# A six-layer transformer block: the first pass's two input loads are parted, and the warping stage runs on VectorE with its seam copies on ScalarE, unrolled

## The edit

In pass A the load step fetches x0T alone and stands behind the value projection, the last reader of x0T. A new fetch step, at the end of `before_core`, loads x0 with a semaphore of its own, for which the residual add waits. ORDER for pass A has one more digit for each stream.

In the warping stage GpSimd keeps only four memsets. Its two code instructions for each chunk stand on VectorE, behind the two comparisons. Both copies across the halves (the seam, and the answer of the walk back) stand on ScalarE, joined to VectorE by semaphores. The square roots are taken slot by slot, six slots ahead, between the seam copies. The three loops are unrolled.

```diff
--- before.py
+++ after.py
@@ -166,7 +166,7 @@
 def entry(phase, s):
 
     if phase == "A":
-        return before_core("A1", s) + core("A1", s) + after_core("A1", s) + [("store", "A1", s)]
+        return before_core("A1", s) + [("fetch", "A", s)] + core("A1", s) + after_core("A1", s) + [("store", "A1", s)]
     if phase == "B":
         q2, k2, v2, *rest2 = before_core("A2", s)
         return ([k2, v2, ("xT", "B", s), q2] + rest2 + core("A2", s) + after_core("A2", s) + mlp(s)
@@ -180,13 +180,13 @@
 
 def last_use(phase, s):
 
-    return {"A": ("norm", "A1", s, 1), "B": ("norm", "A2", s, 0), "C": ("norm", "A3", s, 0),
+    return {"A": ("v", "A1", s), "B": ("norm", "A2", s, 0), "C": ("norm", "A3", s, 0),
             "D": ("expand", "E", s)}[phase]
 
 
 ORDER = {
-    "A": ("003110002030102003013321101011121201211312302201212210002023122022010133231233131322230313"
-          "31222033033333"),
+    "A": ("000031110002030102003011333211010111221201211312230221212210002023312202200133231233131322"
+          "303133122203303333"),
     "B": ("303232331303231030120310322321303033312131331212320130213111122013221223021132020133002211"
           "03230210203310200012131202230101001022032012010101"),
     "C": ("230030000310101100102132100111311001031213121123302212122202011320222310333223332102032012"
@@ -345,6 +345,7 @@
         setup_dve, setup_act, setup_pe, setup_pool = (
             sem("setup_dve"), sem("setup_act"), sem("setup_pe"), sem("setup_pool"))
         inputs_loaded = {p: [sem(f"inputs_loaded_{p}{s}") for s in range(STREAMS[p])] for p in PASSES}
+        x_loaded = [sem(f"x_loaded{s}") for s in range(STREAMS["A"])]
         ctx_loaded = [sem(f"ctx_loaded{s}") for s in range(STREAMS["C"])]
         tokens_stored = {p: [sem(f"tokens_stored_{p}{s}") for s in range(STREAMS[p])] for p in PASSES}
         dist_stored = [sem(f"dist_stored{s}") for s in range(STREAMS["C"])]
@@ -352,8 +353,9 @@
         dist_loaded = [sem(f"dist_loaded{i}") for i in range(2)]
         roots_ready = sem("roots_ready")
         passed = sem("passed")
-        dtw_made, dtw_step, choice_step, turns_stored = sem("dtw_made"), sem("dtw_step"), sem("choice_step"), sem("turns_stored")
-        diagonal_ready, kept_ready, codes_ready = sem("diagonal_ready"), sem("kept_ready"), sem("codes_ready")
+        dtw_made, choice_step, turns_stored = sem("dtw_made"), sem("choice_step"), sem("turns_stored")
+        low_ready, row_ready, seam_ready, codes_ready = sem("low_ready"), sem("row_ready"), sem("seam_ready"), sem("codes_ready")
+        found_ready, turn_ready, answer_ready = sem("found_ready"), sem("turn_ready"), sem("answer_ready")
 
         pj = [stack.enter_context(nc.psum_tensor(f"pj{i}", [P, HALF], F32)) for i in range(BANKS)]
         st = [stack.enter_context(nc.psum_tensor(f"st{i}", [P, HALF], F32)) for i in range(4)]
@@ -636,8 +638,8 @@
                     if kind == "load":
                         tokens = x0[s][:].rearrange("p a b -> p (a b)")
                         if phase == "A":
-                            ck.wait("x_used", ("norm", "A1", s, 1))
-                            moves = [(x0T[s][:].rearrange("p a b -> p (a b)"), io["xT"]), (tokens, io["x"])]
+                            ck.wait("v_ready", ("v", "A1", s))
+                            moves = [(x0T[s][:].rearrange("p a b -> p (a b)"), io["xT"])]
                         elif phase == "B":
                             ck.wait("base_ready", ("norm", "A2", s, 0))
                             moves = [(ctxT[s][:].rearrange("p a b -> p (a b)"), io["ctxT"]), (tokens, x_dram["A"])]
@@ -654,6 +656,10 @@
                                     inputs_loaded[phase][s], 16)
                         for dst, src in moves:
                             sp.dma_start(dst.unsqueeze(1), one(src, b)).then_inc(inputs_loaded[phase][s], 16)
+                    elif kind == "fetch" and what == "A":
+                        ck.wait("x_used", ("norm", "A1", s, 1))
+                        sp.dma_start(x0[s][:].rearrange("p a b -> p (a b)").unsqueeze(1),
+                                     one(io["x"], b)).then_inc(x_loaded[s], 16)
                     elif kind == "fetch":
                         ck.wait("dist_ready", ("dist", "A3", s))
                         sp.dma_start(ctxT[s][:].rearrange("p a b -> p (a b)").unsqueeze(1),
@@ -755,7 +761,7 @@
                         if att == "A1":
                             src = x0T[s]
                             if kind == "q":
-                                loaded(ck, step, 2)
+                                loaded(ck, step, 1)
                         elif att == "A2" and kind != "q":
                             src = ctxT[s]
                             if kind == "k":
@@ -1097,6 +1103,7 @@
                                                 rc[s][:, t, :].unsqueeze(2).to_broadcast([P, H, HD]), ALU.mult)
                         ck.tell(ins, "normed", step)
                         if att == "A1" and t == 1:
+                            dve.wait_ge(x_loaded[s], 16 * (ck.turn + 1))
                             ck.wait("normed", step)
                             ck.tell(dve.tensor_tensor(res[s][:], x0[s][:], at[s][:], ALU.add), "x_used", step)
                     elif kind == "oproj":
@@ -1298,7 +1305,6 @@
         with ExitStack() as where:
 
             W = S // 2
-            DTW_STEPS = 4 + 6 * SLOTS
             PART = 6
             PARTS = SLOTS // PART
             cost = sb("cost", [P, SLOTS + 1, W + 1], F32, where)
@@ -1309,34 +1315,41 @@
             turn = sb("turn", [P, SLOTS + 1], F32, where)
             block = where.enter_context(nc.Block())
 
-            def slot(first, n=1):
-                return cost[:, bass.ds(first, n), :]
-
-            def codes(c, n=PART):
-                return code[:, bass.ds(c, n), :]
-
             @block.sync
             def _(sp):
                 sp.wait_ge(dtw_made, 3)
                 for c in range(PARTS):
                     if c >= 2:
-                        sp.wait_ge(roots_ready, c - 1)
+                        sp.wait_ge(roots_ready, PART * (c - 1))
                     low, high = 1 + c * PART, 1 + (c + 1) * PART
                     for half, shift in ((0, 1), (1, 2)):
                         first, end = max(low, shift), min(high, shift + C)
                         sp.dma_start(cost[nb * half:nb * (half + 1), first:end, 1:W + 1],
                                      dist_dram[:, first - shift:end - shift, W * half:W * (half + 1)]).then_inc(
                                          dist_loaded[c % 2], 16)
-                sp.wait_ge(dtw_step, DTW_STEPS)
+                sp.wait_ge(turn_ready, SLOTS)
                 sp.dma_start(turns_dram, turn[0:nb, 0:SLOTS]).then_inc(turns_stored, 16)
                 sp.wait_ge(turns_stored, 16)
 
             @block.scalar
             def _(act):
-                for c in range(PARTS):
-                    act.wait_ge(dist_loaded[c % 2], 32 * (c // 2 + 1))
-                    part = cost[:, 1 + c * PART:1 + (c + 1) * PART, 1:W + 1]
-                    act.activation(part, part, ACT.Sqrt).then_inc(roots_ready, 1)
+                def root(t):
+                    if t % PART == 0:
+                        act.wait_ge(dist_loaded[t // PART % 2], 32 * (t // PART // 2 + 1))
+                    act.activation(cost[:, t + 1, 1:W + 1], cost[:, t + 1, 1:W + 1], ACT.Sqrt).then_inc(roots_ready, 1)
+
+                for t in range(PART):
+                    root(t)
+                act.wait_ge(dtw_made, 10)
+                for t in range(SLOTS):
+                    if t > 0:
+                        act.wait_ge(row_ready, t)
+                    act.activation(cost[nb:P, t + 1, 0:1], cost[0:nb, t, W:W + 1], ACT.Copy).then_inc(seam_ready, 1)
+                    if t + PART < SLOTS:
+                        root(t + PART)
+                for t in reversed(range(1, SLOTS)):
+                    act.wait_ge(turn_ready, SLOTS - t)
+                    act.activation(found[0:nb, W:W + 1], turn[nb:P, t:t + 1], ACT.Copy).then_inc(answer_ready, 1)
 
             @block.gpsimd
             def _(pool):
@@ -1345,65 +1358,50 @@
                 pool.memset(found[:, W:W + 1], 0.0).then_inc(dtw_made, 1)
                 pool.wait_ge(dtw_made, 3)
                 pool.memset(found[0:nb, W:W + 1], 2.0 * (S - 1)).then_inc(dtw_made, 1)
-                pool.tensor_copy(column[0:nb], twice[0:nb, 0:W]).then_inc(dtw_made, 1)
-                pool.tensor_copy(column[nb:P], twice[nb:P, W:S]).then_inc(dtw_made, 1)
-                pool.wait_ge(dtw_made, 6)
-                with pool.Fori(0, PARTS) as c:
-                    pool.wait_ge(diagonal_ready, c + 1)
-                    pool.tensor_tensor(codes(c * PART), column[:].unsqueeze(1).to_broadcast([P, PART, W]), codes(c * PART),
-                                       ALU.subtract).then_inc(choice_step, 1)
-                    pool.wait_ge(choice_step, c + 1)
-                    pool.sem_inc(passed, 1)
```

(84 more changed lines are left out.)

## The program it belongs to

```python
x = _layernorm(x + self_attention_1(x))                 # A1, 16 heads of 16
x = _layernorm(x + cross_attention(x, ctx))             # A2
x = _layernorm(x + quantized_mlp(x))                    # F
x = _layernorm(x + rotary_attention(x))                 # A3
x = _layernorm(x + warp_align(ctx, x))                  # E
x = _layernorm(x + gated_attention(x))                  # A4

def warp_align(small, large):                           # 77 rows against 256
    D = sqrt(pairwise squared distances)
    R[i, j] = D[i, j] + min(R[i-1, j], R[i, j-1], R[i-1, j-1])
    path = walk back from R[76, 255], at each step to the smallest of
           (diagonal, up, left), ties to the first
    expanded[j] += small[i] for every (i, j) on the path
```

## The kernel as it stood

| | |
|---|---|
| median of 3 runs | 7127.48 us (7126.87 to 7132.86) |
| the profiled execution | 7131.26 us, span 7129.5 us |
| busy over the span | PE 82%, DVE 77%, ACT 53%, POOL 37% |
| from 50 to 1730 us (pass A) | PE 1435.96 us, DVE 1215.91 us, ACT 1032.74 us, POOL 293.62 us busy; granted clock 0.92 |
| from 5100 to 5200 us (warping stage) | DVE 82.58 us, POOL 33.13 us busy; PE and ACT 0.00 us; granted clock 0.50 |
| first SyncE load of the warping stage, and the send of its result | at 5039.45 us and at 5297.07 us |
| one L1375 minimum / L1378 copy / L1380 scan in a slot free of GpSimd | 0.29 / 0.15 / 0.48 us |
| one L1395 product / L1398 maximum / L1400 copy | 0.35 / 0.29 / 0.15 us |
| one L1385 or L1386 comparison, 128x768, mean | 958 ns / 951 ns |
| smallest ScalarE activation in the trace (L426, 128x16) | 215 ns |
| ScalarE table load | 1283 ns, 5 in the whole run |

### One profiled run, no edit

The page is one execution under the profiler, slowest core; times in us unless marked ns, Lnnn a source line. Parts: engine busy times, 40 slices in busy tenths (PEclk is TensorE's granted clock), DMA queues, the critical chain, the costliest instruction groups (busy, mean ns, idle before and its releaser), DMA issues. The chain is left out here.

```text
span 7129.5 us, 143478 instructions
## 1 busy us (share of the span) xinstructions
PE 5831.5 (82%) x54804; PEld 3904.2 (55%) x54914; DVE 5463.8 (77%) x12626; ACT 3784.8 (53%) x6869; POOL 2616.1 (37%) x2600
## 2 busy tenths in 40 slices
PE   6899898688888787876999999999118888888887
PEld 4666566454545455544666666666105666666655
DVE  6777777578888888887777777777657888888886
ACT  4666666444555555553565565556105555555554
POOL 0111111122222222232434434544315666656664
PEclk9999999888888888887999999999658999999998
DMA  1111111100000000000000000100100000000000
GB/s 54 37 44 40 42 38 37 43 15 23 23 20 23 20 23 19 24 21 26 29 25 27 30 27 24 32 27 22 35 17 24 18 27 21 22 27 18 27 27 12
DMA packets 140386, 194.36 MB, mean 27 GB/s; under 512 B 25808, under 2 KB 63696, under 8 KB 139344
## 3 DMA queue, kind: packets, MB, share of 16 engines
q1 hardware_dynamic: 139728, 185.26, 8.2%
HBM read 113.03 MB, written 72.18 MB: 26 GB/s over the span
## 5 line engine op out<-in xcount | busy, mean ns | idle before, releaser
L1079 DVE TENSOR_REDUCE Dmp<-pj 128x2 f32<-128x512 f32 x1024 | 647.1, 683 | 145.5 <-PE pj L794 143.4
L1079 DVE TENSOR_REDUCE Amp<-pj 128x2 f32<-128x512 f32 x1024 | 644.7, 683 | 136.0 <-PE pj L794 135.6
L1079 DVE TENSOR_REDUCE Cmp<-pj 128x2 f32<-128x512 f32 x1024 | 643.2, 683 | 90.0 <-PE pj L794 89.5
L932 ACT ACTIVATE Dpr<-st 128x512 f32<-128x512 f32 x1024 | 528.8, 603 | 314.4 <-PE st L729 313.5
L932 ACT ACTIVATE Apr<-st 128x512 f32<-128x512 f32 x1024 | 528.7, 602 | 288.2 <-PE st L729 286.5
L932 ACT ACTIVATE Cpr<-st 128x512 f32<-128x512 f32 x1024 | 529.5, 606 | 250.5 <-PE st L729 249.1
L1014 POOL TENSOR_SCALAR Bve<-Bmv 128x2 f32<-128x2 f32 x128 | 29.6, 231 | 1346.0 <-DVE Bmv L1145 1346.0
L1014 POOL TENSOR_SCALAR Ave<-Amv 128x2 f32<-128x2 f32 x64 | 14.7, 229 | 1141.2 <-DVE Amv L1145 1141.2
L990 POOL TENSOR_TENSOR Dnrm<-Dnrm,power 128x32 f32<-128x32 f32 x64 | 348.6, 5447 | 161.7 <-DVE Dnrm L1057 161.7
L729 PE MATMUL st<-Dq,Dk 32*128 32x256 f32 x4096 | 361.7, 433 | 51.0 <-DVE Dq L1086 40.4
L932 ACT ACTIVATE Bpr<-st 77x512 f32<-77x512 f32 x512 | 262.0, 593 | 191.5 <-PE st L729 190.8
(11 more groups left out here) (310 smaller groups left out, 15817.8 us busy)
## 6 DMA issues: line engine op xcount, KB each, us to landing
Ax0T<-in_xT SPq DMA_DIRECT2D x64, 256.0 KB, 2.6
Ax<-in_x SPq DMA_DIRECT2D x64, 256.0 KB, 2.9
x_A_scratch<-Ax SPq DMA_DIRECT2D x64, 256.0 KB, 2.0
Bx<-x_A_scratch SPq DMA_DIRECT2D x64, 256.0 KB, 2.9
x_B_scratch<-Bx SPq DMA_DIRECT2D x64, 256.0 KB, 2.0
Cx<-x_B_scratch SPq DMA_DIRECT2D x64, 256.0 KB, 2.8
x_C_scratch<-Cx SPq DMA_DIRECT2D x64, 256.0 KB, 2.0
Dx<-x_C_scratch SPq DMA_DIRECT2D x64, 256.0 KB
```

The lines of the kernel that those rows point to most:

```text
L932: ck.tell(act.activation(dst, st[bank][0:n, :], ACT.Exp, scale=HD ** -0.5), "probs_ready", step)
L1079: ins = dve.tensor_reduce(dst, src, AX.X, ALU.max, negate=True)
```

## Expected

PE, waiting for loads, was taken to bound pass A, and VectorE's serial chain the warping stage. The sum was 7127 - 50 (pass A) - 40 (warping stage) = 7037 us, range 6995 to 7085.

## Measured

The kernel now needs 2.7% less time.

The kernel after takes 6937.76 us (median of 4 runs, 6931.62 to 6940.81) against 7128.71 us before. The ratio is 0.973, with a 95% interval of 0.9713 to 0.9747: 191 us less, where 90 us were forecast.

The account below looks back on a forecast made before the run.

Parts of the forecast that it names:

- both mechanisms: Pass A: transposed input loaded earlier, so its waits vanish; warping stage: VectorE's chain shortens without GpSimd and with copies on ScalarE.
- both terms of the sum: Forecast savings: 50 us from pass A's load waits and 40 us from the warping stage, taken off 7127 us.
- The first of all waits: Pass A, PE's first wait for a load: 22.2 us, mostly weights, expected to stay.
- Of the other 75 us I expect 50 back, since part will reappear as waits on VectorE.: Pass A, PE's input waits beyond the first: 50 of 75 us gained, part reappearing as waits on VectorE.
- 40 us forecast: Warping stage: 26 us over 13 forward chunks and 18 us in the walk back, together about 40 allowing for setup.
- A forward slot was put at 1.10 us: Warping stage, forward: seam copy beside the minimum takes a slot from 1.28 to about 1.10 us.
- a step back at 0.95 us: Warping stage, walk back: copy beside the product takes a step from 1.18 to about 0.95 us, saving 18 us.
- about 0.2 us to start, 0.215, 0.2 back: Warping stage, seam copy on ScalarE: estimated start, run and return times, running beside VectorE's minimum.
- the walk's 0.46 us: Warping stage, walk back: the loop's 0.46 us, counted as part of the 18 us saved there.
- The rival of the table loads: Warping stage: ScalarE reloads of 1.283 us, two for 72 slots, add some 150 us, ending near 7190; held unlikely.

## Looking back

### Why the prediction was wrong in size

**The measured time and its main cause.** The kernel went from 7128.71 to 6937.76 us; 7037 us were forecast, in a range of 6995 to 7085. The direction was right and both mechanisms were there, but both terms of the sum were too small, 50 us for pass A and 40 us for the warping stage. The main cause of the outcome is pass A: with the transposed input asked for behind the value projection, instead of behind the residual add, the q projection no longer waits for it. That change alone, with the warping stage left as it was, took the kernel from 7131 to 7007.57 us. It has two parts, 75.3 us of waits of PE (TensorE) and 46.5 us in which PE's clock had been low behind them. The first of all waits, 22.2 us, was to stay and did, at 21.3 us.

**The step that failed in pass A: "Of the other 75 us I expect 50 back, since part will reappear as waits on VectorE."** It went wrong in two ways.

- None of the 75 us reappeared as another wait; all of it was gained. PE's idle time in pass A fell from 143.3 to 67.8 us, and its longest waits for ScalarE and VectorE are the same 16.7 and 8.5 us as before. The kernel before had signs of it: in the 4 us after a long wait VectorE was busy 0.00 us and ScalarE 0.21 us. They ran dry with PE. And VectorE had room: even after the change it stands idle for 228 of the 1139 us of pass A. I had noted that they ran dry and discounted all the same.
- The clock was left out, a term put at nothing without a reason. After a wait of 4.36 us the q projection ran 3.78 us instead of 1.99 us, at a granted clock of 0.50. The forecast had such a projection in view, 3.78 us long behind a wait of 3.96 us, and did not compare it with one that had not waited. With PE kept busy in these waits by 8 matmuls that nobody reads, with no load moved and q held up as long as before, the kernel took 7096.43 us instead of 7131.42, and pass A was 37.7 us shorter, although PE did more. With 14 such matmuls, which outlast the wait and lengthen all waits together by 34.6 us, pass A was still 11.8 us shorter, which puts the clock at some 46 us. The Trainium skill, "TensorE: Matmul & The Clock Gate", section "What's actually happening", says that throttled is the default state and that activity releases it, with 1.2 and 2.4 GHz as the only two levels; this trace agrees, with 0.50 granted after 4.36 us of idle time and 1.00 again with PE at work from 652 us on.

**Where the loads stand against how they are waited for.** With the loads parted but still issued behind the residual add the kernel took 7089.5 us, 41 us less; placing the transposed load behind the values gave the other 82 us. The order of all other steps is the same in both kernels, so it has no part in this.

**The warping stage: 40 us forecast, 71.9 us measured** (259.0 to 187.1 us). It runs 78 slots forward, six to a chunk, and then walks 78 steps back. That VectorE's chain alone sets its length, that GpSimd's work stretches it and that the copies can go beside it were right. A forward slot was put at 1.10 us and took 0.94; a step back at 0.95 us and took 0.78; before they took 1.28 and 1.18 us. Two sizes failed:

- "about 0.2 us to start, 0.215, 0.2 back" for the seam's copy on ScalarE. With the scan's 0.48 us that round trip makes the 1.10 us. The copy started 0.04 us after the scan, took 0.20 us, and was done before the minimum beside it. In the first slot, where nothing else was left to wait for, the scan began 0.09 us behind the copy (4920.15 against 4919.86 + 0.20 us). In the later ones it began 0.22 us behind it (4931.29 against 4930.87 + 0.20 us), so there the copy did not set the slot. Both copies together gave 23.6 us: with them back on VectorE the stage took 210.7 us.
- The loop. Only the walk's 0.46 us at each turn was counted; 1.28 us less the copy and the gap in front of it is 1.10 us too, so all other gaps of the loop were kept. Unrolled, the gap between a scan and the minimum that needs it is 0.04 instead of 0.15 to 0.16 us, and the one between the walk's maximum and what follows is 0.03 instead of 0.14 us. A slot with all three instructions on VectorE took 1.08 us unrolled and 1.28 us in the loop.

Moving GpSimd's two instructions a chunk to VectorE gave 16.3 us: with them back on GpSimd the stage took 203.4 us. Taken from the 71.9 us, 23.6 and 16.3 leave 32.0 us for the unrolled code. That part is a remainder and was not run alone. It agrees with the slots with all copies on VectorE: 1.08 instead of 1.28 us and 0.96 instead of 1.18, times 78, is 32.8 us. Whether the constant addresses or the constant wait values close the gap was not tried and stays open. The Trainium skill, "SBUF — State Buffer", section "SBUF: two separate sides", says that a VectorE instruction with two inputs in SBUF and a GpSimd instruction that reads it exclude each other for a whole instruction; this trace agrees: a minimum of 0.29 us that started 0.70 us into a GpSimd instruction of 2.45 us took 1.89 us and ended 0.14 us behind it.

**The rival of the table loads**, ScalarE reloading its table between square roots and copies, did not come about: there was one load of 1.283 us in the stage, with 78 square roots and 155 copies. It was also mis-added: two such loads in each of 72 slots are 185 us, not 150, and would have ended near 7220 us, not 7190.

**What was not in the sum.** From the end of the warping stage to the end of the kernel the span grew from 1832.4 to 1837.5 us. In the other kernels run here, whose pass D is the same, it lay between 1828.0 and 1840.0 us, and it was 1838.2 us with the 8 unread matmuls, where neither part of the change was made. So nothing ties these 5 us to the change.

### What to carry to other kernels

Where PE waits for a load, look at how long the same matmuls take after the wait: if they take twice as long, the wait's price is its length plus the slow stretch behind it. Here a load asked for at the last reader of its buffer took both away. Before discounting a removed wait, look whether the other engines stand still in it too; here they did, and all of it came back. In a serial chain of short instructions count the gaps as well as the instructions: unrolling and a second engine for a tiny copy took 0.34 us off a slot of 1.28 us.

### What the runs showed of the hardware that I had not expected

- PE's clock fell to 1.2 GHz in a wait of 4.36 us and not in waits of 1.06 or 1.73 us. Behind waits of 3.1 to 3.4 us, with the loads only parted, a projection of 1.99 us took 2.8 to 3.8 us. The slow time behind each long one cost about 3.1 us (46.5 us over the 15 items between 120 and 1381 us whose stream had them), nearly as much as the wait itself.
- Work that nobody reads, put into a wait, made the kernel faster: 8 matmuls an item in one stream, -35 us; with 14, which outlast the wait, still -11 us.
- ScalarE started 0.04 us behind the VectorE scan whose result it copies, no later than VectorE's own next instruction.
- The minimum that needs the scan before it started 0.15 to 0.16 us behind it in the loop and 0.04 us behind it in unrolled code. This is not so of every pair: the scan still started 0.13 us behind the minimum.
